# A stack of eight transformer sublayers: bias and mask matmuls moved before a tile's operand waits, with new order and bank tables

### What is the reference?

```python
x = x + tanh(g_xattn[0]) * L0_xattn(ctx_2048, layernorm(x), mask_fk1, ...)  # 8 heads, masked
x = x + tanh(g_ffn[0])   * L0_ffn(layernorm(x), ...)   # depth 2: rotary local attention + gelu FF
x = x + tanh(g_xattn[1]) * L1_xattn(layernorm(x), ctx_2048, lens, ...)   # projection + picked patches
x = x + tanh(g_ffn[1])   * L1_ffn(layernorm(x), Wg, A, B)                # top 2 of 8 experts, rank 16
x = x + tanh(g_xattn[2]) * L2_xattn(ctx_2048, layernorm(x), mask_ik0, b)
x = x + tanh(g_ffn[2])   * L2_ffn(layernorm(x), W1, b1, W2, b2)          # ternary weights, 8-bit rows
x = x + tanh(g_xattn[3]) * L3_xattn(layernorm(x), ctx_2048, w_qkv, w_proj, b_proj)   # 16 heads
x = x + tanh(g_ffn[3])   * L3_ffn(layernorm(x), w1, conv_w, conv_b, w2)  # ternary, conv of 3 taps
```

### Which lines change?

Three things change. In TensorE's stages `take` now comes before `tile`. Where a stage begins with a mask or a bias, that matmul now stands before the waits for the tile's operands: the causal mask, the masks and logit bias of `scores64` (now in a function `masks64`), the key and value bias, the layers' output biases and the convolution bias. And the tables of times and of banks are new, with PERIOD 464 where it was 489. What is computed is the same.

```diff
-PERIOD = 489
+PERIOD = 464
...
-    l2f_qt 2399, l2f_hid 2431, l2g_qt 2494, l2g_out 2520, (and all other times of the eight lanes)
+    l2f_qt 2452, l2f_hid 2491, l2g_qt 2514, l2g_out 2544,
...
-l0f0_sc 6 2 l0f0_sub          (first bank, number of banks, readers)
+l0f0_sc 6 2 l0f0_sub
-l0f1_sc 6 2 l0f1_sub
+l0f1_sc 2 2 l0f1_sub
-l3a1_sc 1 2 l3a1_sub
+l3a1_sc 2 2 l3a1_sub
...
                 def turn_many(wait, name, of, n):
                     yield name
+                    take(name)
                     tile(wait)
-                    take(name)
...
-                def scores64(n, q, part, masks):
+                def masks64(n, masks):
                     name = f"{n}_sc"
-                    bank = BANKS[name][0]
+                    take(name)
+                    settle(pe, "pe_waits")
                     for m in range(2):
                         mm(pair_of_banks(name, 256)[:, m], mask_sel[masks], ...)
                         if masks:
                             mm(pair_of_banks(name, 256)[:, m], ones3, ...)
+
+                def scores64(n, q, part):
+                    bank = BANKS[f"{n}_sc"][0]
+                    settle(pe, "pe_waits")
                     for b in range(2):
...
                     yield f"{n}_sc"
-                    tile(f"{n}_qts")
                     take(f"{n}_sc")
                     settle(pe, "pe_waits")
                     for h2 in range(2):
                         mm(pair_of_banks(f"{n}_sc", 256)[:, h2], ident_bf[:], bc(causal[:], 1, 4), start=True, stop=False)
+                    tile(f"{n}_qts")
+                    settle(pe, "pe_waits")
...
                     yield f"{n}_out"
+                    bias_first(f"{n}_out", f"ff{L}")
                     tile(f"{n}_gated")
-                    bias_first(f"{n}_out", f"ff{L}")
...
                 yield "l0a_kv"
+                take("l0a_kv")
+                mm(ps("l0a_kv", 0, D), ones3, bias_rows("v"), start=True, stop=False)
                 pe.wait_ge(signal(f"first_in{s}"), loaded(i, FIRST_LOADS))
-                take("l0a_kv")
-                settle(pe, "pe_waits")
-                mm(ps("l0a_kv", 0, D), ones3, bias_rows("v"), start=True, stop=False)
...
                 yield "l2a_sc"
+                masks64("l2a", 1)
                 tile("l2a_ht")
                 pe.wait_ge(signal(f"second_in{s}"), loaded(i, 32))
-                take("l2a_sc")
-                settle(pe, "pe_waits")
-                scores64("l2a", ht[:, s, :], k_part[:, s, 0:BANK], 1)
+                scores64("l2a", ht[:, s, :], k_part[:, s, 0:BANK])
...
                 yield "l3f_hid"
+                take("l3f_hid")
+                mm(ps("l3f_hid"), ones3, bias_rows("conv", HID), start=True, stop=False)
                 tile("l3f_qts")
-                take("l3f_hid")
                 settle(pe, "pe_waits")
-                mm(ps("l3f_hid"), ones3, bias_rows("conv", HID), start=True, stop=False)
```

More of the change, by code:

```diff
@@ L39 @@
 BIASES = 1408
-PERIOD = 489
+PERIOD = 464
 PE_TIMES = """
[L44 to L51, removed]
+    l0a_kv 847, l0a_yt 901, l0a_q 920, l0a_sc 975, l0a_pt 1016, l0a_pv 1045, l0a_ot 1056, l0a_out 1073,
+    l0f0_yt 1106, l0f0_qk 1127, l0f0_v 1204, l0f0_qkt 1281, l0f0_sc 1294, l0f0_pt 1382, l0f0_pv 1409, l0f0_ot 1467,
+    l0f0_wo 1475, l0f0_sh 1509, l0f0_lt 1559, l0f0_hid 1570, l0f0_out 1630, l0f1_yt 1657, l0f1_qk 1706, l0f1_v 1747,
+    l0f1_qkt 1834, l0f1_sc 1867, l0f1_pt 1925, l0f1_pv 1938, l0f1_ot 1964, l0f1_wo 1981, l0f1_sh 2005, l0f1_lt 2029,
+    l0f1_hid 2035, l0f1_out 2082, l1a_yt 2112, l1a_out 2123, l1f_yt 2147, l1f_lg 2199, l1f_ot 2261, l1f_out 2261,
+    l2a_yt 2322, l2a_sc 2322, l2a_pt 2345, l2a_pv 2378, l2f_qt 2452, l2f_hid 2491, l2g_qt 2514, l2g_out 2544,
+    l3a_yt 2577, l3a_qkv 2590, l3a0_sc 2611, l3a1_sc 2688, l3a0_pt 2697, l3a0_pv 2750, l3a1_pt 2763, l3a1_pv 2797,
+    l3a_tt 2805, l3a_ot 2847, l3a_out 2864, l3f_qt 2942, l3f_hid 2957, l3g_qt 3015, l3g_out 3022
@@ L52 @@
     """
 ACT_TIMES = """
[L54 to L58, removed]
@@ L59 @@
-    l3a0_exp 2673, l3a0_pts 2734, l3a1_exp 2750, l3a0_os 2750, l3a1_pts 2783, l3a1_os 2793, l3a_ots 2837,
-    l3f_round 2890, l3f_qts 2908, l3f_bent 2947, l3g_round 2982, l3g_qts 2999
+    l0a_vs 892, l0a_ht 904, l0a_exp 1007, l0a_pts 1021, l0a_ots 1054, l0f0_hs 1110, l0f0_sq 1162, l0f0_vs 1259,
+    l0f0_qts 1276, l0f0_exp 1370, l0f0_pts 1403, l0f0_ots 1460, l0f0_lts 1538, l0f0_bent 1587, l0f1_hs 1676,
+    l0f1_sq 1734, l0f1_vs 1803, l0f1_qts 1845, l0f1_exp 1888, l0f1_pts 1900, l0f1_ots 1963, l0f1_lts 2031,
@@ L61 @@
+    l0f1_bent 2063, l1a_ht 2104, l1f_ht 2191, l1f_tanh 2215, l1f_ots 2292, l2a_ht 2317, l2a_exp 2338, l2a_pts 2347,
+    l2f_round 2445, l2f_qts 2458, l2f_bent 2470, l2g_round 2499, l2g_qts 2538, l3a_ht 2603, l3a_q 2603, l3a_vs 2624,
+    l3a0_exp 2733, l3a0_pts 2737, l3a1_exp 2757, l3a0_os 2757, l3a1_pts 2782, l3a1_os 2797, l3a_ots 2821,
+    l3f_round 2894, l3f_qts 2926, l3f_bent 2960, l3g_round 3007, l3g_qts 3023
     """
 PATCH_TIMES = """
-    patch_sq 499, patch_power 1260
+    patch_sq 0, patch_power 1315
@@ L64 @@
     """
 DVE_TIMES = """
[L66 to L79, removed]
+    l0a_st 762, l0a_var 782, l0a_eps 806, l0a_y 862, l0a_k 968, l0a_qs 969, l0a_max 994, l0a_sub 999, l0a_inv 1055,
@@ new lines @@
+    l0a_o 1057, l0a_x 1064, l0f_st 1085, l0f_var 1098, l0f_eps 1098, l0f_y 1115, l0f0_den 1177, l0f0_turned 1196,
+    l0f0_qkn 1255, l0f0_max 1349, l0f0_sub 1388, l0f0_inv 1447, l0f0_o 1452, l0f0_y1 1489, l0f0_st 1515,
+    l0f0_var 1515, l0f0_eps 1520, l0f0_y 1528, l0f0_gated 1599, l0f0_x 1660, l0f1_den 1750, l0f1_turned 1763,
+    l0f1_qkn 1817, l0f1_max 1899, l0f1_sub 1901, l0f1_inv 1937, l0f1_o 1947, l0f1_y1 1987, l0f1_st 2004,
+    l0f1_var 2011, l0f1_eps 2011, l0f1_y 2028, l0f1_gated 2071, l0f1_x 2091, l1a_st 2092, l1a_var 2097,
@@ new lines @@
+    l1a_eps 2100, l1a_y 2109, l1a_x 2141, l1f_st 2141, l1f_var 2141, l1f_eps 2174, l1f_lgs 2197, l1f_top 2202,
+    l1f_mid 2218, l1f_rest 2247, l1f_sel 2247, l1f_w 2250, l1f_o 2255, l1f_x 2296, l2a_st 2314, l2a_var 2348,
+    l2a_eps 2348, l2a_y 2359, l2a_max 2362, l2a_sub 2362, l2a_inv 2387, l2a_o 2387, l2a_x 2393, l2f_st 2393,
+    l2f_var 2400, l2f_eps 2433, l2f_y 2433, l2f_abs 2447, l2f_lim 2447, l2f_inv 2449, l2f_step 2460, l2f_pre 2471,
+    l2g_abs 2500, l2g_lim 2502, l2g_inv 2512, l2g_step 2543, l2g_x 2543, l3a_st 2543, l3a_var 2556, l3a_eps 2558,
@@ L80 @@
+    l3a_y 2574, l3a_part 2604, l3a0_max 2629, l3a0_sub 2641, l3a1_max 2725, l3a1_sub 2744, l3a_inv 2832, l3a_o 2847,
+    l3a_x 2860, l3f_st 2865, l3f_var 2867, l3f_eps 2873, l3f_y 2876, l3f_abs 2884, l3f_lim 2910, l3f_inv 2910,
+    l3f_step 2914, l3f_q 2915, l3f_act 2982, l3g_abs 2988, l3g_lim 2988, l3g_inv 2997, l3g_step 3019, l3f_x 3078
     """
 POOL_TIMES = """
-    l0a_rstd 574, l0a_part 698, l0f_rstd 924, l0f0n_rstd 1015, l0f0_rot 1023, l0f0_one 1058, l0f0_rstd 1339,
-    l0f1n_rstd 1568, l0f1_rot 1568, l0f1_one 1601, l0f1_rstd 1868, l1a_rstd 1961, l1f_rstd 2032, l2a_rstd 2140,
@@ L84 @@
-    l2f_rstd 2239, l2f_xb 2385, l3a_rstd 2435, l3f_rstd 2787
+    l0a_rstd 867, l0a_part 972, l0f_rstd 1116, l0f0n_rstd 1267, l0f0_rot 1267, l0f0_one 1286, l0f0_rstd 1493,
+    l0f1n_rstd 1798, l0f1_rot 1829, l0f1_one 1851, l0f1_rstd 1975, l1a_rstd 2136, l1f_rstd 2235, l2a_rstd 2332,
+    l2f_rstd 2394, l2f_xb 2594, l3a_rstd 2594, l3f_rstd 2832
     """
 PICK_TIMES = """
-    pick_reach 442, picks 1563
+    pick_reach 1031, picks 1452
     """
 SP_TIMES = """
-    l0a_dup 0, l0f0_dup 459, l0f1_dup 642, second 1295, first 1299, third 1525, store 2202
+    l0a_dup 1275, l0f0_dup 1541, l0f1_dup 1915, second 2405, first 2556, third 2813, store 3405
@@ L91 @@
     """
 PREP_TIMES = """
-    turn0 867, turn1 975, ends 1104, scaled0 1192, scaled1 1263, scaled2 1326,
-    scaled3 1384, whole0 1404, whole1 1525, whole2 1570, whole3 1694, ternary0 1694,
-    ternary1 1777, ternary2 1816, ternary3 1884, tap0 1942, tap1 1950, tap2 2038
+    turn0 993, turn1 1084, ends 1176, scaled0 1254, scaled1 1348, scaled2 1446,
+    scaled3 1488, whole0 1514, whole1 1598, whole2 1659, whole3 1749, ternary0 1749,
+    ternary1 1816, ternary2 1898, ternary3 1936, tap0 1986, tap1 2003, tap2 2070
@@ L96 @@
     """
 BANK_TABLE = """
[L98 to L107, removed]
+l0a_kv 0 1 l0a_k
+l0a_yt 5 1 l0a_ht
+l0a_q 5 1 l0a_qs
+l0a_sc 2 2 l0a_sub
+l0a_pt 0 1 l0a_pts
+l0a_pv 2 2 l0a_o
+l0a_ot 0 1 l0a_ots
+l0a_out 6 1 l0a_x
+l0f0_yt 0 1 l0f0_hs
+l0f0_qk 3 2 l0f0_turned
 l0f0_v 0 1 l0f0_vs
-l0f0_qkt 1 2 l0f0_qts
+l0f0_qkt 6 2 l0f0_qts
 l0f0_sc 6 2 l0f0_sub
-l0f0_pt 2 1 l0f0_pts
@@ L112 @@
-l0f0_pv 1 2 l0f0_o
-l0f0_ot 2 1 l0f0_ots
-l0f0_wo 2 1 l0f0_y1
+l0f0_pt 4 1 l0f0_pts
+l0f0_pv 6 2 l0f0_o
+l0f0_ot 1 1 l0f0_ots
+l0f0_wo 6 1 l0f0_y1
 l0f0_sh 7 1 l0f0_y
-l0f0_lt 6 1 l0f0_lts
+l0f0_lt 2 1 l0f0_lts
 l0f0_hid 6 2 l0f0_gated
[L118 to L122, removed]
-l0f1_sc 6 2 l0f1_sub
-l0f1_pt 3 1 l0f1_pts
+l0f0_out 7 1 l0f0_x
+l0f1_yt 5 1 l0f1_hs
+l0f1_qk 1 2 l0f1_turned
```

(95 more changed lines are left out.)

### Where does the old version spend its time?

How to read it: one execution, slowest core, us unless ns; L and a number is a source line. 1 busy time by engine, 2 the same in 40 slices (tenths; PEclk the granted TensorE clock), 3 DMA queues, 4 the chain that set the end, 5 groups by cost and what they waited for, 6 DMA issues and landing times.

```text
span 1758.6 us, 42092 instructions
## 1 busy us (share of the span) xinstructions
PE 1474.8 (84%) x16270; PEld 1005.9 (57%) x16270; DVE 1367.9 (78%) x4054; ACT 965.0 (55%) x1992; POOL 743.2 (42%) x1143
## 2 busy tenths in 40 slices
PE   2567888899888889999888889998988889988764
PEld 1445565666566555666656566666566566665432
DVE  3356788887888888888888889888788888887652
ACT  1134565666566665666665565566555556565432
POOL 4244454433444554433544454444444554442200
PEclk9688899998999998999999999999899999998875
DMA  6001110111111110111111111011111110111100
GB/s 205 4 8 27 39 40 15 39 41 41 29 41 41 40 40 16 39 41 41 41 29 41 40 40 29 26 41 41 41 29 40 40 40 17 28 31 30 27 23 3
DMA packets 130948, 64.36 MB, mean 37 GB/s; under 512 B 97591, under 2 KB 123575, under 8 KB 130494
## 3 DMA queue, kind: packets, MB, share of 16 engines
q1 hardware_dynamic: 130750, 61.66, 13.5%
HBM read 50.05 MB, written 2.14 MB: 30 GB/s over the span
## 4 chain that ended last, share of the span: by engine, by line
PE 35%; DVE 35%; ACT 13%; POOL 8%; issue 7%; POOLq 2%; DVEq 0%
PE ps_all L1619 5%; DVE mx L1013 3%; POOL rden L507 3%; PE ps_all L1392 3%; PE ps_all L1575 3%; DVE wide_b L1016 3%; ACT wide_a L743 3%; DVE wide_b L1070 3%; POOL wide_a L507 3%; PE ps_all L1332 3%; DVE wide_a L1105 2%; DVE wide_a L1067 2%; PE ps_all L1418 2%; DVE den L1061 2%; DVE stats L982 2%
## 5 line engine op out<-in xcount | busy, mean ns | idle before, releaser
L507 POOL TENSOR_TENSOR rstd<-rstd,minus_half 128x1 f32<-128x1 f32 x320 | 177.1, 554 | 815.4 <-DVE rstd L991 815.4
L1013 DVE TENSOR_REDUCE mx<-ps_all 128x8 f32<-128x1024 f32 (+1 forms) x192 | 166.4, 867 | 133.0 <-PE ps_all L1354 96.6
L1332 PE MATMUL ps_all<-ident,wide_b 128*128 128x128 f32 x1024 | 173.8, 303 | 23.1 <-ACT wide_b L756 15.1
L507 POOL TENSOR_TENSOR rden<-rden,minus_half 128x16 f32<-128x16 f32 x64 | 187.6, 2931 | 9.4
L507 POOL TENSOR_TENSOR wide_a<-wide_a,wide_b 128x256 f32<-128x256 f32 x256 | 177.4, 725 | 0.0
L743 ACT COPY wide_a<-ps_all 128x512 f32<-128x512 f32 (+1 forms) x192 | 136.4, 729 | 61.3 <-PE ps_all L1332 36.9
L1332 PEld LDWEIGHTS ps_all<-ident,wide_b 128*128 128x128 f32 x1024 | 124.7, 153 | 53.2 <-ACT wide_b L756 18.4
L1392 PE MATMUL ps_all<-w_qkv,ht_shift 128*128 128x512 f32 x256 | 150.0, 717 | 2.2 <-ACT ht_shift L766 2.2
L743 ACT COPY ht<-ps_all 128x128 f32<-128x128 f32 x160 | 42.9, 268 | 193.1 <-PE ps_all L1325 193.0
L756 ACT ACTIVATE wide_b<-wide_b 128x512 f32<-128x512 f32 (+1 forms) x160 | 114.7, 717 | 44.2 <-DVE wide_b L1016 43.8
L743 ACT COPY wide_c<-ps_all 128x512 f32<-128x512 f32 (+1 forms) x96 | 69.9, 728 | 113.0 <-PE ps_all L1332 111.4
(11 more groups left out here) (267 smaller groups left out, 3714.5 us busy)
## 6 DMA issues: line engine op xcount, KB each, us to landing
wide_a<-in_k SPq DMA_DIRECT2D x64, 256.0 KB, 3.1
wide_c<-wide_c SPq DMA_DIRECT2D x128, 64.0 KB, 2.2
v_pad<-in_v SPq DMA_DIRECT2D x32, 256.0 KB, 3.8
v_pair<-in_v SPq DMA_DIRECT2D x32, 136.0 KB, 2.7
ctx_t<-in_ctx_t SPq DMA_DIRECT2D x32, 128.0 KB, 2.7
ctx_s<-in_ctx SPq DMA_DIRECT2D x32, 128.0 KB, 3.2
xin<-in_x SPq DMA_DIRECT2D x32, 64.0 KB, 2.6
mask_row<-in_mask_f SPq DMA_DIRECT2D x32, 64.0 KB, 3.0
```

The lines of the kernel that those rows point to most:

```text
L507: return gp.tensor_tensor(o, a, b, op)
L1013: v.tensor_reduce(most, of, AX.X, ALU.max).then_inc(*done(f"{n}_max"))
L1332: m = nc.tensor.transpose(ps(name, c * P, P), of[:, c * P:c * P + P], ident[:])
```

### How fast was the old version?

| what | before |
|---|---|
| median of 3 runs | 1748.58 us (1740.39 to 1751.47) |
| the profiled execution's own time | 1760.33 us |
| its span on the core | 1758.6 us |
| PE busy | 1474.8 us (84%) |
| DVE busy | 1367.9 us (78%) |
| ACT busy | 965.0 us (55%) |
| POOL busy | 743.2 us (42%) |
| mean granted TensorE clock | 0.911 of full speed |

### Did it help?

Run time went down by 4.0%.

The changed kernel takes 1,677.0 us, the median of 4 runs (1,673.9 to 1,683.3), against 1,750.0 us for the kernel before. The ratio is 0.960, with a 95% interval of 0.955 to 0.965. That is 73 us faster, three times the 24 us forecast and outside the range.

What follows compares the result with a forecast made beforehand. No engine is full; waits closing a loop through in-order queues set the cadence. Gains of 0.4 and 0.4 us make it 46.5 us: 31 x 0.8 = 25 us less, 1,748.6 to about 1,724. Predicted 1,726 us, range 1,698 to 1,757.

Steps and rivals of the forecast that it cites:

- The cadence is 47.32 us, and 31 of them make 1,467 us.: Steady stretch: chain of waits repeats every 47.32 us; 31 repeats make 1,467 of 1,758.6 us, the other 292 setup, fill, drain.
- The moved masks and biases bring 0.4 us a repeat.: TensorE: mask and bias matmuls leave their place behind operand waits; up to some 1.2 us a repeat, counted as 0.4.
- Fitting anew brings 0.4 us net, since it shifts waits as often as it removes them.: New order: can at most close TensorE's 5.1 us idle per repeat, but shifts waits too; counted as 0.4 us net.
- Fill and drain unchanged.: Start and end of the kernel, outside the steady repeats: claimed to keep their time, so only the 31 repeats gain.
- Slower by a long wait in an in-order queue, 1,780 us.: Long queue wait falls on a tile's longest dependency: 1 us more a repeat, 1,780 us; slower by over 1%: chance 0.14.

### Why was the prediction wrong?

The forecast was the right way and far too small: 1,726 us with a range down to 1,698, against 1,677.0 measured; 24 us of gain where 73 came.

**The main cause of the outcome is TensorE's clock.** In the old order TensorE stood idle 1.3 us for the operands of the fourth layer's first scores, behind a stretch that was already thin, and in 16 of 28 repeats the clock then fell to 1.2 GHz in those scores or in the long matmuls of queries, keys and values (QKV) behind them: 3.39 us for four, against 1.88 to 1.99 us at 2.4 GHz. Another 14 stretches began behind a wait of 1.3 to 1.5 us before the causal mask. In the new order the first wait is gone, the second is 0.33 us, and of 31 stretches at the half clock 8 are left, all of 3.4 us. Between 400 and 1400 us the granted clock went from 0.94 to 0.99, with TensorE idle for the same time (103 and 105 us). In the old kernel the clock was shown to be a cause, not a companion: with five useless matmuls put into that one wait it went to 1.00 and the kernel got 27 us faster (ratio 0.983), and with the same five put into a busy stretch the clock stayed at 0.95 and it got 24 us slower. Why the filled first wait also keeps the clock up behind the second was not found. That the new order gains in the same way is read from the traces: with the new tables alone the kernel took 1,699.9 us at a clock of 0.99, and its full-clock repeat was no shorter than before.

With the first wait filled the clock rose to 1.00, and in the old order TensorE was busy for only 2.69 of some 4 us before it fell. This agrees with what the Trainium skill says in "TensorE: Matmul & The Clock Gate", section "What's actually happening": the array's clock is gated to 1.2 or 2.4 GHz by how busy TensorE has been recently, so activity is what releases the gate.

**In numbers, for a repeat of one tile** (the first 28 repeats of each profiled execution; a full-clock repeat is one in which the granted clock is 1.00 throughout; the excess is the difference of the two means):

| kernel | profiled execution, us | mean, us | at full clock, of 28 | their mean, us | excess, us |
|---|---|---|---|---|---|
| before | 1,760.3 | 49.52 | 3 | 47.32 | 2.19 |
| moved matmuls alone | 1,750.9 | 49.57 | 2 | 47.40 | 2.17 |
| new tables alone | 1,699.8 | 47.67 | 19 | 47.42 | 0.25 |
| new tables, score masks moved | 1,687.0 | 47.19 | 18 | 46.85 | 0.34 |
| after | 1,673.9 | 46.80 | 20 | 46.49 | 0.31 |
| before, wait filled | 1,719.1 | 48.13 | 26 | 48.05 | 0.07 |

The excess fell by 1.9 us and the full-clock repeat by 0.8 us: 28 x 1.9 = 53 us and 28 x 0.8 = 23 us of the 76 us that these repeats lost. The other 10 us came from the start and the end. The profiled execution of the kernel before is 10 us above its median and that of the kernel after 3 us below; if the clock is the reason, it has some 40 of the 73 us between the medians. That is an estimate.

**"The cadence is 47.32 us, and 31 of them make 1,467 us."** This is the step that failed. The 47.32 us was read from one repeat of the chain, from 837 to 884 us, with the clock at 1.00. Only 3 of 28 repeats were like it; the mean was 49.5 us. The sum should have warned: 292 us were left for start and end, where the first convolution begins at 229.4 us and the span ends 16 us after the last tile's begins. So should the window row, with a clock of 0.96, and the clock of 0.911 over the span. A cost of 2.2 us a repeat was never in the sum, and the change took most of it away.

**"The moved masks and biases bring 0.4 us a repeat."** The mechanism held only with the new order, and there the size was 0.9 us at the full clock (47.42 to 46.49), 0.6 of it the score masks; the whole kernel took 1,699.9 us without the moves and 1,677.0 us with them. With the old order the moves alone brought nothing: 1,759.7 against 1,748.0 us. The masks did leave their place behind the wait, but the 0.35 us came back in the waits of later stages, and the wait before the causal mask was for the bank, ahead of which it could not go. Together the two parts gain 73 us; the tables alone gain 48 (1,699.9 us) and the moves alone lose 12.

**"Fitting anew brings 0.4 us net, since it shifts waits as often as it removes them."** At the full clock it brought nothing: 47.3 before, 47.4 us with the new tables alone. TensorE's idle time indeed only moved: the 1.3 us before the fourth layer's first scores went, and 1.40 us appeared before the transposes. What the step left out is that the place of a wait is worth something by itself, 1.9 us a repeat here.

**"Fill and drain unchanged."** They gave 10 us, 6.6 of it before the first convolution.

**"Slower by a long wait in an in-order queue, 1,780 us."** Nothing of the sort occurred; VectorE's longest total wait, for the scores, fell from 56.0 to 19.8 us.

### What carries over to other kernels?

Take the cadence of a steady stage over all its repeats, not over two, and look at the granted clock of each: where two repeats of the same program differ by 2 us, the difference is a cost to be priced. When TensorE is some 90% busy, ask of each gap what runs behind it; here a wait of 1.3 us cost 1.5 us more in the four long matmuls that came right after it (3.39 us instead of 1.88). Moving work ahead of a wait pays only if that wait is on the chain and the next wait does not take the time back, which is decided by the order around it.

### What did the runs show of the hardware?

- More work can be faster: five matmuls without a use, 1.35 us per tile, took 27 us off the kernel, because they stood in a gap; the same five elsewhere added 24 us.
- The clock does not fall in each repeat of the same program. Three of 28 repeats of the kernel before took 47.3 us, the others 48.3 to 51.7 us, with the same gaps in them.
- Filling the first of two gaps kept the clock up after the second too (14 stretches at the half clock behind it became 2), while filling the longest gap of the new order left its slow stretch in place (341 and 349 ns for the matmuls in it). The length of a gap alone does not tell whether the clock falls behind it: in the new order all 8 falls came behind a wait of 0.84 us and none right behind one of 1.40 us.
